# Rounding to the FP4 grid in two steps, the second one on ScalarE, in a four-layer language model tower

**Trace summary.** How to read it: one execution, slowest core, us unless ns; L and a number is a source line. 1 busy time by engine, 2 the same in 40 slices (tenths; PEclk the granted TensorE clock), 3 DMA queues, 4 the chain that set the end, 5 groups by cost and what they waited for, 6 DMA issues and landing times. The chain is left out here.

```text
span 1971.3 us, 24518 instructions
## 1 busy us (share of the span) xinstructions
PE 1531.5 (78%) x8404; PEld 899.0 (46%) x8404; DVE 1307.5 (66%) x2524; ACT 974.6 (49%) x1915; POOL 229.0 (12%) x488
## 2 busy tenths in 40 slices
PE   3595557879999997693389899927886949994997
PEld 2363333335555554341264456524554425552565
DVE  5665985458988883759632366578995858755444
ACT  4474973426756664358412366512221616672564
POOL 3000000003323231000000200000000023333000
PEclk9697768969999998897699899968997959997999
DMA  4000003632322200100000000010000464401001
GB/s 99 1 6 14 1 0 126 210 104 68 97 68 74 78 17 25 69 0 0 0 32 0 14 1 1 1 45 0 0 1 28 116 148 67 67 3 43 0 0 43
DMA packets 48307, 82.26 MB, mean 42 GB/s; under 512 B 12013, under 2 KB 35310, under 8 KB 46102
## 3 DMA queue, kind: packets, MB, share of 16 engines
q1 hardware_dynamic: 46422, 77.31, 14.4%
q0 software_dynamic: 768, 2.10, 0.8%
q10 hardware_dynamic: 1008, 1.44, 0.3%
HBM read 59.30 MB, written 21.39 MB: 41 GB/s over the span
## 5 line engine op out<-in xcount | busy, mean ns | idle before, releaser
L868 ACT ACTIVATE l1a_pt<-l1a_st_ps 128x384 f32<-128x384 f32 (+1 forms) x384 | 178.9, 531 | 128.2 <-PE l1a_st_ps L773 126.4
L940 DVE TENSOR_REDUCE l1a_top<-l1a_s_ps 128x2 f32<-128x768 f32 (+3 forms) x256 | 199.7, 820 | 38.0 <-PE l1a_s_ps L753 35.6
L717 POOL TENSOR_SCALAR_AFFINE_SELECT l1a_pt<-l1a_pt 128x256 f32<-128x256 f32 x256 | 101.2, 408 | 500.4 <-ACT l1a_pt L868 500.4
L747 PE MATMUL l1a_s_ps<-l_ks,l_qs 96*128 96x384 bf16 (+3 forms) x512 | 109.8, 319 | 17.5 <-DVE l1a_top L940 9.9
L773 PE MATMUL l1a_st_ps<-l_qs,l_ks 98*128 98x512 bf16 (+3 forms) x512 | 113.7, 303 | 11.2 <-ACT l1a_pt L868 10.1
L868 ACT ACTIVATE l3a_pt<-l3a_st_ps 128x384 f32<-128x384 f32 (+1 forms) x192 | 90.2, 535 | 61.8 <-PE l3a_st_ps L773 60.4
L940 DVE TENSOR_REDUCE l3a_top<-l3a_s_ps 128x2 f32<-128x768 f32 (+3 forms) x128 | 99.8, 821 | 26.7 <-PE l3a_s_ps L753 25.7
L788 PE MATMUL l1a_o_ps<-l1a_pt,l_v 128*32 128x512 f32 (+3 forms) x1024 | 84.1, 448 | 5.1 <-DVE l1a_o L974 5.1
L1390 DVE CUSTOM_DVE_ANT_0 l2a_probs<-l2a_s_ps,bias_table 128x512 f32<-128x512 f32 (+3 forms) x128 | 56.1, 487 | 38.5 <-PE l2a_s_ps L1262 38.1
L747 PE MATMUL l3a_s_ps<-l_ks,l_qs 96*128 96x384 bf16 (+3 forms) x256 | 57.7, 332 | 27.0 <-PEq L240 25.0
L747 PEld LDWEIGHTS l1a_s_ps<-l_ks,l_qs 96*128 96x128 bf16 x512 | 44.5, 101 | 59.0 <-DVE l1a_top L940 20.2
(11 more groups left out here) (473 smaller groups left out, 3584.3 us busy)
## 6 DMA issues: line engine op xcount, KB each, us to landing
l_ks<-k SPq DMA_DIRECT2D x192, 64.0 KB, 2.2
l_qs<-q SPq DMA_DIRECT2D x192, 64.0 KB, 2.3
q<-l1p_parts SPq DMA_DIRECT2D x16, 384.0 KB, 2.8
k<-l1p_parts SPq DMA_DIRECT2D x16, 384.0 KB, 2.9
l_ks<-k SPq DMA_DIRECT2D x48, 128.0 KB, 4.9
l_qs<-q SPq DMA_DIRECT2D x48, 128.0 KB, 7.1
q<-l3p_parts SPq DMA_DIRECT2D x8, 384.0 KB, 4.0
k<-l3p_parts SPq DMA_DIRECT2D x8, 384.0 KB, 6.9
```

What stands on the lines that cost most here:

```text
L717: pool.affine_select(out=tiles, in_=tiles, compare_op=ALU.is_ge, fill=0.0, base=0, pattern=[[0, 2], [1, P]], channel_multiplier=-1).then_i ...
L747: ins = pe.matmul(s_ps[:, slot + u, lo:hi], qs[0:ROWS, at[0], at[1], qb * P:(qb + 1) * P], ks[0:ROWS, at[0], at[1], 0:hi - lo], start=(k = ...
L868: act.activation(pt[:, p % NB, i % 2, lo:hi], st_ps[:, n % 3, 0:hi - lo], ACT.Exp).then_inc(exped, 1)
L940: ins = dve.tensor_reduce(col[:, :, qb], s_ps[:, slot:slot + 2, lo:hi], AX.X, ALU.max, negate=True)
```

**Old kernel.**

- time, median of 3 runs: 1972.26 us (1969.95 to 1973.02)
- profiled execution: time, span: 1973.1 us, 1971.3 us
- 1330 to 1350 us: busy PE, DVE, ACT; granted clock: 12.49, 14.26, 6.14 us; 0.65
- 1350 to 1380 us: the same: 25.46, 27.62, 7.48 us; 0.94
- 1380 to 1480 us: the same: 89.13, 96.44, 25.34 us; 1.00
- 1480 to 1512 us: the same: 22.30, 22.79, 5.23 us; 0.88
- gated product of a tile (L2490, two operations): 0.93 to 0.95 us
- row statistics (L110): 0.42 us, the next operation starts 0.33 us after it

**Reference program.**

```python
_GRID = [0.0, 0.5, 1.0, 1.5, 2.0, 3.0, 4.0, 6.0]
_MID  = [0.25, 0.75, 1.25, 1.75, 2.5, 3.5, 5.0]
def fp4_quant_dequant(x):                    # blocks of 16 along the last dim
    scale = jnp.maximum(jnp.max(jnp.abs(xb), axis=-1, keepdims=True) / 6.0, 1e-12)
    xn = xb / scale
    idx = jnp.searchsorted(_MID, jnp.abs(xn))
    return _GRID[idx] * jnp.sign(xn) * scale
def fp4_linear(x, w):
    return jnp.einsum('bsk,nk->bsn', fp4_quant_dequant(x), fp4_quant_dequant(w))
gate = fp4_linear(x, w_gate)                 # 256 -> 704
y = fp4_linear(x, w_up)
h = jax.nn.silu(gate) * y
out = fp4_linear(h, w_down)                  # 704 -> 256, added to the residual
```

**Modification.** The rounding is split. `round_fp4` masks two bits of the exponent, adds the masked value times MAGIC/2 and takes it away again, each in one fused operation: that rounds values of 2 and more to steps of 1 or 2. ScalarE then adds MAGIC/2 (`lift`), and VectorE takes that away and multiplies by the block's scale in one more fused operation. Between the two, VectorE now does the gated product of the next turn and the statistics. The weights keep the rounding of before.

```diff
--- before.py
+++ after.py
@@ -2403,7 +2403,23 @@
     return dve.tensor_tensor(v, v, bcast(top, 2, shape), ALU.mult)
 
 
-CUT_STEPS = 8
+BINADES = 0x40800000
+ROUND_STEPS = 6
+
+
+def round_fp4(dve, c, x, blocks, top, inv, magic):
+
+
+
+    shape = [x.shape[0], blocks, 16]
+    v = x.rearrange("p (b e) -> p b e", e=16)
+    c(dve.tensor_reduce(top, v, AX.X, ALU.max, apply_absolute_value=True))
+    c(dve.tensor_scalar(top, top, 1.0 / 6, 1e-12, ALU.mult, ALU.max))
+    c(dve.reciprocal(inv, top))
+    c(dve.scalar_tensor_tensor(out=v, in0=v, scalar=BELOW, in1=bcast(inv, 2, shape), op0=ALU.mult, op1=ALU.mult))
+    c(dve.tensor_scalar(magic.bitcast(I32), x.bitcast(I32), BINADES, None, ALU.bitwise_and))
+    c(dve.scalar_tensor_tensor(out=x, in0=magic, scalar=MAGIC / 2, in1=x, op0=ALU.mult, op1=ALU.add))
+    return dve.scalar_tensor_tensor(out=x, in0=magic, scalar=-MAGIC / 2, in1=x, op0=ALU.mult, op1=ALU.add)
 
 
 def ffn2(nc, h, ident, stats, a):
@@ -2425,6 +2441,8 @@
         ready, blank, w_chain, w_cut, w_turned, w_copied = (s.sem("loaded"), s.sem("blank"), s.sem("w_chain"),
                                                             s.sem("w_cut"), s.sem("w_turned"), s.sem("w_copied"))
         chain, cut_done, x_turned, xt_ready = s.sem("chain"), s.sem("cut_done"), s.sem("x_turned"), s.sem("xt_ready")
+        rounded, raised, half_set = s.sem("rounded"), s.sem("raised"), s.sem("half_set")
+        half, tops = s.sb("half", [P, 1]), s.sb("tops", [P, 2, (HID + D) // 16])
         less_ready, xn_ready, g_done, u_done = s.sem("less_ready"), s.sem("xn_ready"), s.sem("g_done"), s.sem("u_done")
         act_ready, hid_made, h_turned = s.sem("act_ready"), s.sem("hid_made"), s.sem("h_turned")
         ht_ready, y_done, added = s.sem("ht_ready"), s.sem("y_done"), s.sem("added")
@@ -2458,6 +2476,7 @@
 
                 for t in (rg, ru):
                     pool.memset(t[:, IT - 1, :], 0.0).then_inc(blank, 1)
+                pool.memset(half[:], MAGIC / 2).then_inc(half_set, 1)
 
             @block.vector
             def _(dve):
@@ -2473,33 +2492,44 @@
                     dve.wait_ge(w_cut, n + 1)
 
                 c = Chain(dve, chain)
+
+                def multiply(i):
+                    dve.wait_ge(act_ready, i - 1)
+                    dve.wait_ge(u_done, i - 1)
+                    if i >= 4:
+                        dve.wait_ge(h_turned, i - 3)
+                    for lo, hi in SPANS:
+                        ins = dve.tensor_tensor(both[:, i % 2, lo:hi], act_g[:, lo:hi], u_ps[:, lo // SEQ, 0:hi - lo],
+                                                ALU.mult)
+                    ins.then_inc(hid_made, 1)
+
                 for i in range(NT + 4):
                     now = both[:, i % 2]
                     if i >= 4:
                         dve.wait_ge(y_done, i - 3)
                         dve.tensor_tensor(h[:, i - 4, :], h[:, i - 4, :], y_ps[:, 0:D], ALU.add).then_inc(added, 1)
+                    lo, hi = 0 if i >= 2 else HID, HID + D if i < NT else HID
+                    n = hi - lo
+                    if i < NT + 2:
+                        if i < NT:
+                            dve.wait_ge(xn_ready, i + 1)
+                        if i >= 2:
+                            dve.wait_ge(hid_made, i - 1)
+                        if i >= 2:
+                            dve.wait_ge(cut_done, i - 1)
+                        round_fp4(dve, c, now[:, lo:hi], n // 16, tops[:, i % 2, 0:n // 16], inv[:, 0:n // 16],
+                                  magic[:, 0:n]).then_inc(rounded, 1)
+                        assert c.n == ROUND_STEPS * (i + 1), c.n
+                    if 1 <= i < NT + 1:
+                        multiply(i + 1)
                     if i >= 5:
                         dve.wait_ge(added, i - 4)
                         collect(dve, stats, h, i - 5)
-                    if 0 <= i - 2 < NT:
-                        dve.wait_ge(act_ready, i - 1)
-                        dve.wait_ge(u_done, i - 1)
-                        if i >= 4:
-                            dve.wait_ge(h_turned, i - 3)
-                        for lo, hi in SPANS:
-                            ins = dve.tensor_tensor(now[:, lo:hi], act_g[:, lo:hi], u_ps[:, lo // SEQ, 0:hi - lo],
-                                                    ALU.mult)
-                        ins.then_inc(hid_made, 1)
-                        dve.wait_ge(hid_made, i - 1)
                     if i < NT + 2:
-                        if i < NT:
-                            dve.wait_ge(xn_ready, i + 1)
-                        lo, hi = 0 if i >= 2 else HID, HID + D if i < NT else HID
-                        n = hi - lo
-                        cut_fp4(dve, c, now[:, lo:hi], n // 16, top[:, 0:n // 16], inv[:, 0:n // 16],
-                                magic[:, 0:n]).then_inc(cut_done, 1)
-                        dve.wait_ge(cut_done, i + 1)
-                        assert c.n == CUT_STEPS * (i + 1), c.n
+                        dve.wait_ge(raised, i + 1)
+                        v = now[:, lo:hi].rearrange("p (b e) -> p b e", e=16)
+                        dve.scalar_tensor_tensor(out=v, in0=v, scalar=-MAGIC / 2, in1=bcast(tops[:, i % 2, 0:n // 16], 2,
+                                                 [P, n // 16, 16]), op0=ALU.add, op1=ALU.mult).then_inc(cut_done, 1)
                 dve.wait_ge(added, NT)
                 collect(dve, stats, h, NT - 1)
 
@@ -2512,6 +2542,12 @@
                         act.wait_ge(x_turned, i - 1)
                     act.activation(both[:, i % 2, HID:HID + D], h[:, i, :], ACT.Identity, bias=less[:, i:i + 1],
                                    scale=norm.rstd[:, i:i + 1]).then_inc(xn_ready, 1)
+
+                def lift(i):
+                    lo, hi = 0 if i >= 2 else HID, HID + D if i < NT else HID
+                    act.wait_ge(rounded, i + 1)
+                    act.activation(both[:, i % 2, lo:hi], both[:, i % 2, lo:hi], ACT.Identity,
+                                   bias=half[:]).then_inc(raised, 1)
 
                 act.wait_ge(less_ready, 1)
                 normalise(0)
@@ -2520,6 +2556,8 @@
                     act.wait_ge(w_turned, g + 1)
                     act.activation(dst, t_ps[0:rows, g % 2, 0:dst.shape[1]], ACT.Copy).then_inc(w_copied, 1)
 
+                act.wait_ge(half_set, 1)
+                lift(0)
                 for i in range(NT + 2):
                     if i < NT:
                         act.wait_ge(x_turned, i + 1)
@@ -2541,6 +2579,8 @@
                         for lo, hi in SPANS:
                             ins = act.activation(act_g[:, lo:hi], g_ps[:, lo // SEQ, 0:hi - lo], ACT.Silu)
                         ins.then_inc(act_ready, 1)
+                    if i + 1 < NT + 2:
+                        lift(i + 1)
 
             @block.tensor
             def _(pe):
```

**Estimate beforehand.** VectorE was taken to bound the stage from tile 4 on. Savings of 7.7 us in tiles 5 to 15 and 1.1 us in the last two, less 1.5 us at the start, net about 7.3 us: 1965.0 us, range 1961.0 to 1969.5.

**Outcome.** The edit hardly moved the run time (-0.46%).

The kernel takes 1964.49 us against 1973.68 us (medians of 10 runs each); the ratio is 0.9954, 95% interval 0.9943 to 0.9966, so 0.46% or about 9.1 us faster. The forecast was 1965.0 us. The profiled execution took 1965.29 us, its span is 1963.3 us.

The account below looks back on a forecast made before the run.

Parts of the forecast that it names:

- The bound: Stage from tile 4 on: VectorE, busy 96.4 of 100 us, sets the tile; its new 9.08 us stays above TensorE's 8.70.
- The cover: During ScalarE's addition (1.0 us, handovers 0.1): gated product (0.94 us) and statistics (0.33 us net) fill VectorE's time, no waiting.
- The term that was too small: Tiles 5 to 15: VectorE's tile shrinks by 0.70 us to 9.08 us, 11 x 0.70 = 7.7 us saved.
- Start and end: Start of the stage: 1.5 us lost by tile 4; last two, narrower tiles: about 1.1 us saved.
- The other side: Tile loop at the start's low clock: u about 3 us later, tile 11.2 us, kernel about 1985 us; slower had 0.04.

**Why the prediction was right, and where it was short.**

**Main cause.** The kernel became about 9.1 us faster (ratio 0.9954, 0.9943 to 0.9966) because a turn of the tile loop went from 9.78 to 8.83 us. VectorE, busy 96.4 of 100 us before, set that turn, and its chain of dependent operations got shorter in two ways. The order alone, with the gated product and the statistics ahead of the last rounding step but all nine operations still on VectorE, took 9.40 us a turn: 0.38 of the 0.95 us. The two-step arithmetic, which takes one operation of 0.66 us off VectorE, brought the other 0.57. Each of these turns is read from one trace; within a trace the turns repeat to 0.01 us, in the changed kernel in pairs of 8.78 and 8.87 us.

**The bound was named rightly.** The prediction said that VectorE sets the turn and that TensorE's 8.70 us a tile stand behind it. After the change both are near: VectorE busy 97.3 and TensorE 98.3 of 100 us, and in every second turn VectorE's addition to the residual starts 0.10 us late because TensorE's last product has only just ended. With the masking of the exponent left out as well, 0.69 us less on VectorE, the turn fell to 8.63 us only, with TensorE busy 100 of 100 us. That is where this lever ends.

**The cover was named rightly.** The prediction said that the product and the statistics fill ScalarE's addition. ScalarE took 1.10 us (1.0 estimated), from 1405.58 to 1406.68 us, and VectorE's next step started at 1406.70 us, about 0.04 us later than it would have started without that wait. So the cover was just short, not ample. With the product put back at the start of its turn, VectorE waited 0.9 us a turn for ScalarE, the turn took 9.82 us and the kernel 1978.08 us, slower than before by 0.18% (0.03 to 0.34%). So the work moved to ScalarE pays only because something else is there to do meanwhile.

For ScalarE's addition there was no row before the change. The Trainium skill, page ScalarE: Activation LUTs, section What ACT_TABLE_LOAD costs, gives about 280 ns plus 0.833 ns per column for an activation whose bias is a per-partition operand; for 960 columns that is an estimate of 1.08 us, and the trace's 1.096 us agrees.

**The term that was too small.** The prediction counted 0.70 us a turn, the operation taken off VectorE with its gap, and 7.7 us over 11 turns. Measured were 0.95 us a turn and 11.15 us from turn 4 to turn 16. Those are twelve turns: one turn too few was counted (0.67 us), and the other eleven brought 0.25 us each more than forecast. The missing 0.25 us lie in VectorE's waits for its own results. In the old order each step of the chain, and the gated product and the last step too, was followed by a wait for its result; in the new order the operation behind the second addition, behind the product and behind the last step needs none of it and starts early: 1.08 us after a 1.16 us operation in place of 1.19, 0.86 in place of 0.97 us behind the product. The prediction took its 0.70 us off a turn of 9.78 us that contained these waits, and left them in. The changed kernel with only those three waits put back took 9.08 us a turn, the very figure that the prediction had summed, and 2.97 us more from turn 4 to turn 16. Most of the 0.13 us between this 0.25 and the order's 0.38 is lost again in the change: about 0.04 us a turn to the wait for ScalarE and 0.05 us to the one for TensorE. The rows of the kernel before already showed it: the addition to the residual lasts 0.42 us, and the statistics, which don't wait for it, start 0.34 us later.

The Trainium skill, page VectorE: DVE Perf Modes, sections The DRAIN you can't avoid and Rules for kernel authors, reports eight copies that took the same time with a semaphore after each as with one after the last, and advises to count operations and not semaphores. The runs here differ: the waits cost 0.10 to 0.13 us each behind these operations, and the measurement decides. The first of these sections also says: "A next op that is not held starts earlier"; with that the trace agrees (1.08 us after a 1.16 us operation). The page Perfetto Trace Analysis of the Trainium skill, section Optimizing Scalar/DVE Operations, gives VectorE about 60 ns of data-access overhead for an operation on SBUF and says that the profile shows about twice that, since the half that is write acknowledgement overlaps with the next operation. By that the overlap would be an estimated 0.06 us; the trace has 0.08 us.

**Start and end.** Forecast were 1.5 us lost up to turn 4 and 1.1 us won in the last turns; measured 1.13 and 0.89 us. Two reasons were given for the start: TensorE's second tile is delayed, and ScalarE's first addition stands behind the copies of the weights. Both came. That addition kept VectorE waiting 1.81 us, and TensorE's first transposes came 5.05 us after the end of the weights' rounding in place of 4.10; the other three kernels with ScalarE's addition have 5.04 to 5.25 us there, the one with the order alone 4.09. The second tile's transposes came 15.37 us after that point in place of 11.52, but most of this was made up by turn 4. How the 1.13 us divide is not shown. With the order alone the start lost 0.19 us, and with ScalarE's addition and the product at its old place 1.04 us, which points to the trip to ScalarE. But TensorE's granted clock, which the prediction left out of this term, rose at different times: the first gate product took 5.06 us in place of 4.06, the third one 2.62 us in place of 4.20 (0.50 and 1.00 being the clock's two levels, 1.2 and 2.4 GHz: 0.50 from 1345.02 to 1350.02 us after the change and 0.68 in the same five us of the stage before).

**The other side didn't come.** The loop from the transposes over u and the product back to the transposes could have become the limit at a low clock. From 1380 to 1480 us the granted clock was 1.00, as before, and the product found u ready: u ended at 1411.30 + 2.53 = 1413.83 us, and the product started at 1414.34 us. The 1985 us that the prediction gave for this case are too low by its own terms: eleven turns of 11.2 in place of 9.78 us add 15.6 us, which makes about 1988.

**Why the total came so close.** The stage shrank by 10.9 us in the profiled execution where 7.3 us were forecast; the kernel's median fell by 9.2 us, with an interval from 6.7 to 11.3 us by the ratio. The forecast gain of 7.3 us lies within it, but the saving per turn was short by a quarter. That the time itself, 1965.0 us, was met within 0.5 us is in part luck: the forecast started from 1972.26 us, the median of three runs, and the median of ten was 1973.68 us; the higher start and the larger gain nearly cancel.

**What to carry over.**

Where a chain of dependent operations bounds an engine, moving a step to another engine pays only if independent work of the first engine is put into the gap; move that work at the same time. Count the waits for own results as part of the chain: an independent operation between two dependent ones is worth the wait it replaces, here 0.25 us a turn from three places. Cover that is only just long enough costs a little at once: here 0.04 us a turn. Before going further on one engine, read how far behind the next one stands: here 0.20 us.

**What the runs showed of the hardware beyond that.**

A VectorE operation with two tensors as inputs on 960 columns lasts 1.14 to 1.16 us in the records, a TENSOR_SCALAR 0.66 us. An operation that waits for the two-input one starts 1.18 to 1.20 us after its start; one that waits for nothing starts 1.06 to 1.08 us after it. TensorE's own chain of a tile, 8.70 us from its first transpose to the end of its last product, repeats every 8.63 us where nothing makes it wait, because the next tile's transposes start before the modelled end of the last product.
